# Last attention unit of the second layer: where its transposes, low parts and weight splits stand in each engine's order

### Which function is being tuned?

```python
ada = (timestep_embed @ ada_w + ada_b)[:, None, :]
shift1, scale1, gate1, shift2, scale2, gate2 = jnp.split(ada, 6, axis=-1)
x1 = _ln(x) * (1.0 + scale1) + shift1
qkv = (x1 @ qkv_w + qkv_b).reshape(Bc, Tc, 3, H, DH)      # H = 16, DH = 128
q, k, v = (qkv[:, :, 0], qkv[:, :, 1], qkv[:, :, 2])
attn = softmax(einsum('bthd,bshd->bhts', q, k) * DH ** -0.5)
attn_out = einsum('bhts,bshd->bthd', attn, v).reshape(Bc, Tc, INNER) @ out_w + out_b
x = x + gate1 * attn_out                                  # this is x2 in the kernel
x2 = _ln(x) * (1.0 + scale2) + shift2
h = gelu(x2 @ ffn_w1 + ffn_b1, approximate=False)         # FFN width 1024
x = x + gate2 * (h @ ffn_w2 + ffn_b2)
```

### Which lines change?

In the last unit the four turns of x2 stand at groups 7 to 10 where they stood at 5 to 8, one turn of z2 stands at group 11, and the other three stand around the two products with the values of the unit before. DVE runs the statistics and norms of the four tiles ahead of any modulation; modulations and the low parts of the heads follow in the order of those products, and ACT's copies likewise. The split of the last weight piece goes from the seventh unit to the last, behind the norm chain; on POOL the low parts of FFN slices 0 and 1 go there too. ACT splits FFN slice 5 behind the first two heads and the first two gelus where it came ahead of them, and takes the second gelu ahead of those heads. DVE forms the fifth hidden low part ahead of the modulation of tile 6. No work is added or removed.

```diff
--- before.py
+++ after.py
@@ -367,8 +367,8 @@
         SLICE_SLOT = (2, 4, 5, 0)
         HIDDEN = (6, 7, 2, 3)
         Z2_BANK = (6, 7, 3, 6, 6, 7, 6, 7)
-        X2_BEHIND = (5, 6, 7, 8)
-        Z2_BEHIND = (9, 10, 11)
+        X2_BEHIND = (7, 8, 9, 10)
+        Z2_BEHIND = (11,)
 
         def up_bank(n):
             return 3 - n % 2 if n < MM else 4 + n % 4
@@ -611,10 +611,8 @@
                         inv_root(stat[:, 32 + t:33 + t], bst[:, t, 7:8], 1, 1.0, 1e-6, s_lrstd)
                     if t >= c * CT + 2:
                         mod_lo(t - 2, t - 2, mt[:, t % 2, :], s_xn1_ready)
-            for i in range(RAWS, NP1):
+            for i in range(RAWS, NP1 - 1):
                 piece_lo(NPROJ + i, raw_p[:, i % RAWS, :], i % WSLOTS)
-            for f in range(2):
-                slice_lo(MI + f, f, 4)
             for c in range(CHUNKS):
                 for t in range(c * CT, (c + 1) * CT):
                     pool.wait_ge(s_ln2st, t + 1)
@@ -622,6 +620,9 @@
                 for t in range(c * CT, (c + 1) * CT):
                     mod_lo(TILES + t, t, mt2[:, t % 4, :], s_xn3_ready)
                 if c == 0:
+                    slice_lo(MI, 0, 4)
+                    slice_lo(MI + 1, 1, 4)
+                    piece_lo(NPROJ + NP1 - 1, raw_p[:, (NP1 - 1) % RAWS, :], (NP1 - 1) % WSLOTS)
                     for f in range(2, MM):
                         slice_lo(MI + f, f, 4)
 
@@ -879,8 +880,6 @@
                             slice_hi(MI + k - 2, k - 2, 4)
                         if k in X2_BEHIND:
                             take_x2(X2_BEHIND.index(k))
-                        if k in Z2_BEHIND[1:]:
-                            mod2_hi(Z2_BEHIND.index(k) - 1)
                     act.wait_ge(s_proj1, n + 1)
                     src = ps[:, n % 2, :]
                     if k < 8:
@@ -896,9 +895,6 @@
                         A(v1[:, u % 2, k - 8, :], src, ACT.Copy).then_inc(s_q1_copied, 1)
                 if u == 0:
                     mod_hi(TILES - 1, TILES - 1, mt[:, 1, :])
-                if u == U - 1:
-                    mod2_hi(2)
-
             def take_pv1(u, heads):
                 for h in heads:
                     n = 4 * u + h
@@ -917,13 +913,25 @@
                     take_x1(t)
                 if t >= 1:
                     mod_hi(t - 1, t - 1, mt[:, (t - 1) % 2, :])
-            TAKEN = ((), (6, 7, 8), (9,), (10, 11, 12), (13, 14, 15), (16, 17), (18, 19), ())
+            def last_piece():
+                i = NP1 - 1
+                used_sem, count = piece_free(i)
+                act.wait_ge(used_sem, count)
+                piece_hi(NPROJ + i, i % RAWS, i % WSLOTS)
+
+            TAKEN = ((), (6, 7, 8), (9,), (10, 11, 12), (13, 14, 15), (16, 17), (18,), ())
             for u in range(U):
                 take_proj1(u)
-                if u >= 1:
+                if 1 <= u < U - 1:
                     take_pv1(u - 1, (0, 1))
                 if u == U - 1:
+                    mod2_hi(0)
+                    take_pv1(u - 1, (0,))
+                    mod2_hi(1)
+                    take_pv1(u - 1, (1,))
+                    mod2_hi(2)
                     mod2_hi(3)
+                    last_piece()
                 act.wait_ge(s_s1_shifted, u + 1)
                 A(sm_e[:], sm_s[:], ACT.Exp, scale=DH ** -0.5).then_inc(s_e1, 1)
                 if u >= 1:
@@ -956,11 +964,12 @@
 
             A(junk[:, 0, 0:1], half[:, 0:1], ACT.Gelu)
             act.wait_ge(s_proj1, 12 * U)
-            for f in range(2, 6):
+            for f in range(2, 5):
                 slice_hi(MI + f, f, 4)
             take_ffn(0)
+            take_ffn(1)
             take_pv1(U - 1, (0, 1))
-            take_ffn(1)
+            slice_hi(MI + 5, 5, 4)
             take_pv1(U - 1, (2, 3))
             for f in range(6, MM):
                 slice_hi(MI + f, f, 4)
@@ -1352,8 +1361,13 @@
                 modulate(ps[:, Z2_BANK[t], 0:D], TILES + t, t, mt2[:, t % 4, :], 4, 4, 3, s_xn3_ready)
 
             for u in range(U):
-                if u >= 1:
+                if 1 <= u < U - 1:
                     low_heads(u - 1, (0, 1))
+                if u == U - 1:
+                    low_heads(u - 1, (0,))
+                    modulate2(2)
+                    low_heads(u - 1, (1,))
+                    modulate2(3)
                 softmax1_head(u)
                 if u >= 1:
                     low_heads(u - 1, (2, 3))
@@ -1369,11 +1383,12 @@
                             stats2(t)
                         if 1 <= t <= CT:
                             apply2(t - 1)
-                        if t >= 2:
-                            modulate2(t - 2)
+                    modulate2(0)
+                    modulate2(1)
             hidden_lo(0)
-            low_heads(U - 1, (0, 1))
+            low_heads(U - 1, (0,))
             hidden_lo(1)
+            low_heads(U - 1, (1,))
             low_heads(U - 1, (2, 3))
             add_out(U - 1)
             residual2(1, range(DK))
@@ -1389,8 +1404,8 @@
             modulate2(4)
             apply2(7)
             modulate2(5)
+            hidden_lo(4)
             modulate2(6)
-            hidden_lo(4)
             modulate2(7)
 
             def router_shift(c):
@@ -1871,11 +1886,13 @@
                 if u == 1:
                     pe.wait_ge(s_xn1_ready, TILES)
                     pe.wait_ge(s_xT1_copied, TILES)
+                for h in (0, 1):
+                    if u == U - 1:
+                        turn_z2(1 + h)
+                    if u >= 1:
+                        pv1(u - 1, h)
                 if u == U - 1:
                     turn_z2(CT - 1)
-                if u >= 1:
-                    pv1(u - 1, 0)
-                    pv1(u - 1, 1)
                 if u == 0:
                     pe.wait_ge(s_x1_ready, 4)
                 scores1(u)
```

### Where does the old version spend its time?

The page is one execution under the profiler, slowest core; times in us unless marked ns, Lnnn a source line. Parts: engine busy times, 40 slices in busy tenths (PEclk is TensorE's granted clock), DMA queues, the critical chain, the costliest instruction groups (busy, mean ns, idle before and its releaser), DMA issues.

```text
span 641.7 us, 13476 instructions
## 1 busy us (share of the span) xinstructions
PE 603.3 (94%) x5512; PEld 506.1 (79%) x5512; DVE 381.2 (59%) x672; ACT 341.8 (53%) x860; POOL 208.0 (32%) x218
## 2 busy tenths in 40 slices
PE   4688999999999999999999999999999989899996
PEld 1567888888888888888877878888787868678875
DVE  3589788777876565785765244171424566574543
ACT  2495687767785544553345454454544445456430
POOL 0566343444426503651234040140403233331000
PEclk9588999999999999999999999999999989999989
DMA  8551000000000148355002020111200010200023
GB/s 278 187 229 44 2 2 3 3 2 3 1 2 3 59 131 241 114 180 164 1 2 67 2 98 2 34 56 46 75 25 0 2 34 2 87 12 1 1 67 131
DMA packets 13676, 38.35 MB, mean 60 GB/s; under 512 B 2320, under 2 KB 3856, under 8 KB 13008
## 3 DMA queue, kind: packets, MB, share of 16 engines
q1 hardware_dynamic: 13376, 36.46, 17.8%
q10 hardware_dynamic: 240, 1.05, 0.6%
HBM read 36.39 MB, written 1.11 MB: 58 GB/s over the span
## 4 chain that ended last, share of the span: by engine, by line
PE 76%; DVE 10%; ACT 5%; DMA 3%; issue 2%; SPq 1%; POOL 1%; DVEq 0%; ACTq 0%
PE ps L1471 18%; PE ps L1473 17%; PE ps L1472 17%; PE ps L1589 8%; PE ps L1774 4%; PE ps L1548 2%; DMA xT<-in_x_T 2%; ACT hid L683 2%; PE ps L1762 1%; PE ps L1578 1%; PE ps L1566 1%; PE ps L1500 1%; PE ps L1959 1%; DVE strm_lo L1309 1%; SPq L444 1%
## 5 line engine op out<-in xcount | busy, mean ns | idle before, releaser
L516 POOL TENSOR_TENSOR w_lo<-raw_w,w_hi 128x1024 fp32r<-128x1024 f32 x24 | 58.5, 2457 | 160.7 <-ACT w_hi L652 138.0
L1309 DVE SCALAR_TENSOR_TENSOR strm_lo<-ps,col,strm_hi 128x512 fp32r<-128x512 f32 x32 | 23.9, 751 | 103.1 <-ACT strm_hi L909 102.1
L1471 PE MATMUL ps<-w_hi,act_hi 128*128 128x512 f32 x160 | 66.0, 412 | 5.4 <-DVE act_lo L1061 2.7
L891 ACT ACTIVATE work<-ps,col 128x512 f32<-128x512 f32 x64 | 44.0, 689 | 45.7 <-PE ps L1473 45.6
L1471 PE MATMUL ps<-act_hi,w_hi 128*128 128x512 f32 x160 | 64.3, 402 | 2.0 <-ACT work L891 0.9
L1472 PE MATMUL ps<-w_lo,act_hi 128*128 128x512 f32 x160 | 63.5, 397 | 0.0
L1473 PE MATMUL ps<-w_hi,act_lo 128*128 128x512 f32 x160 | 63.4, 396 | 0.0
L1473 PE MATMUL ps<-act_hi,w_lo 128*128 128x512 f32 x160 | 62.9, 393 | 0.0
L1472 PE MATMUL ps<-act_lo,w_hi 128*128 128x512 f32 x160 | 62.8, 393 | 0.0
L1589 PE MATMUL ps<-raw_w,xT 128*128 128x256 f32 x256 | 61.3, 380 | 0.0
L1589 PEld LDWEIGHTS ps<-raw_w,xT 128*128 128x128 f32 x256 | 46.3, 190 | 5.3
(11 more groups left out here) (197 smaller groups left out, 1447.3 us busy)
## 6 DMA issues: line engine op xcount, KB each, us to landing
raw_w<-in_w_attn SPq DMA_DIRECT2D x20, 512.0 KB, 4.1
raw_s<-in_w_moe SPq DMA_DIRECT2D x11, 384.0 KB, 6.2
work<-comb_dram SPq DMA_DIRECT2D x21, 128.0 KB, 2.9
raw_w<-in_w_qkv SPq DMA_DIRECT2D x4, 512.0 KB, 12.2
raw_w<-in_w_o SPq DMA_DIRECT2D x1, 2048.0 KB, 7.8
work<-comb_dram SPq DMA_DIRECT2D x8, 256.0 KB, 5.7
raw_s<-in_w_ffn SPq DMA_DIRECT2D x8, 256.0 KB, 2.7
bd<-in_w_ada SPq DMA_DIRECT2D x1, 1536.0 KB, 6.4
```

The costliest lines, as they stand in the source:

```text
L516: G.tensor_tensor(flat(w_lo[:, slot]), raw, flat(f32(w_hi[:, slot])), ALU.subtract).then_inc(s_piece_lo, 1)
L891: A(dst[:, h * BANK:(h + 1) * BANK], src, ACT.Identity, bias=c_(b, 4 * j + h)).then_inc(s_q1_copied, 1)
L1309: V.scalar_tensor_tensor(flat(strm_lo[:, n % SS]), ps[:, 4 + n % 2, :], c_("bv", 4 * UNITS[u][0] + h), flat(f32(strm_hi[:, n % SS])), ALU. ...
L1471: mm(dst, ah, bh, start=start and i == 0, stop=False, **flags)
```

### What were the times without the change?

| | before |
|---|---|
| time, median of 3 runs | 646.57 us (644.41 to 647.66) |
| profiled execution, its own time | 643.56 us |
| its span in the trace | 641.7 us |
| PE busy | 603.3 us, 94% of the span |
| PEld / DVE / ACT / POOL busy | 79% / 59% / 53% / 32% |
| chain that ended last: PE, DVE, ACT, DMA | 76%, 10%, 5%, 3% |
| mean granted PE clock | 0.975 of full speed |

### What was predicted before the run?

PE, busy nearly all the time, was taken to bound the kernel. Gains of 4.2 us (x2 wait 2.6, low clock 1.6), 1.0 and 0.8, about 6 us, less 0.7 for new waits, gave 641.2 us, range 638.8 to 643.9.

### What happened to the run time?

Run time went down by 0.99%.

| | before | after |
|---|---|---|
| time, median (range) | 645.49 us (643.39 to 647.75), 6 runs | 638.89 us (634.72 to 640.09), 6 runs |
| ratio, 95% interval | | 0.9901 (0.9872 to 0.9931) |
| profiled execution, its own time | 643.56 us | 637.45 us |
| its span | 641.7 us | 635.1 us |
| PE busy | 603.3 us | 599.4 us |

The kernel became 6.6 us faster (4.5 to 8.3 by the interval of the ratio). Lines of the file moved by the change: L1471 to L1473 of before are L1486 to L1488 of after, L1328 is L1337, L1309 is L1318, L1339 is L1348 and L1815 is L1830.

What follows compares the result with a forecast made beforehand.

Steps and rivals of the forecast that it cites:

- clock term: Last unit, behind PE's stall at the first x2 turn: clock averaging 0.90 over 16.4 us costs 1.6 us, which should vanish.
- With two groups ahead of the turn, the wait for x2 vanishes: First x2 turn, last unit: PE arrives 2.7 us later in its work, at about 520.3; the 2.6 us wait goes.
- FFN slice 5 split behind the first two heads and gelus gives 1.0 us: Heads of the last unit: about half of PE's 1.9 us wait for a head's low part goes, 1.0 us.
- The fifth hidden low part ahead of a modulation gives 0.8 us: Fifth hidden low part: no longer behind a modulation, so PE's 0.8 us wait for it goes.
- 0.7 us taken off for small new waits: Ahead of the last softmax: tightly packed z2 turns, modulations and heads' low parts, plus the weight piece's copy, cost 0.7 us.
- The way to a slower kernel: POOL, slices 0 and 1 some 20 us later: slices 3 and 4 load late, PE stalls, near 650 us; slower: 0.04.

### Why was the prediction right, and which of its steps were not?

The prediction was 641.2 us, faster; measured were 638.89 us against 645.49 us (ratio 0.9901, 0.9872 to 0.9931). Direction and range held, the time by 0.1 us above the range's lower end; the gain was 6.6 us instead of the 5.3 us forecast, and 1.1 us of the miss in the time is the kernel before, whose median was 646.57 us over three runs and 645.49 over six. Its waits were forecast at 3.7 us net and measured at 3.2. Its clock term had the right size by luck, as told below.

**The main cause, outright.** PE waits less in and behind the last attention unit: in the trace the wait for x2 goes from 2.61 us to none, the wait for a head's low part from 1.92 to 0.67, the wait for the fifth hidden low part from 0.81 to none, against one new wait of 1.43 us. That is 3.2 us net, and the parts came back or went away when they were switched: with the turns put back PE waited 1.85 us again and the kernel took 641.12 us; with the later orders put back it waited 2.0 and 0.8 us again and took 642.07 us; with only the turns and the orders around the products changed it took 642.95 us, with only the later orders 640.54 us. The rest goes mostly with PE running less time at 1.2 GHz. In the profiled executions that is two stretches of the kernel before (clock 0.56 and 0.55 from 520.2 to 524 us, 0.64 and 0.51 from 612 to 616 us, 1.7 us each) which the kernel after does not have. Over all runs whose clock was recorded, span times (1 - granted clock) was 16.6 us before (57 runs, taken beside the experiments, standard error 0.4) and 14.3 us after (6 runs, standard error 1.4): some 2.3 us less, with an error of 1.4. With that time taken off, the spans were 626.3 us before and 621.9 us after (standard errors 0.2 and 0.6), 4.4 us less: the 3.2 us of waits, and 1.2 us that they do not account for, about two standard errors. So the waits are shown, the low clock's part is not, and it is open whether the change earned any of it. In three of the ten traces the clock fell near 210 us too, where no edit touches the code and PE's longest wait is 0.6 us, so part of what separates two executions is chance.

**With two groups ahead of the turn, the wait for x2 vanishes: right.** PE reached the turn at 520.5 us, DVE had x2 at 519.8. DVE was 0.4 us earlier than read off, though the engines were some 0.35 us later there: one operation that had taken 1.48 us beside POOL's low parts of the FFN slices took 0.75 us without them. With that move alone in the kernel before, the operation took 0.75 us and the wait was 1.89 us; the time stayed at 645.35 us.

The Trainium skill, "SBUF — State Buffer", section "Who interferes with whom", says that a VectorE operation with both tensor inputs in SBUF contends with GpSimd's reads, and that the one that comes second waits. By that rule the operation, which came at 516.58 us, would wait until POOL's ended at 517.51 us and end near 518.3 us; it ended at 518.06 us, so the trace agrees within 0.2 us. The same instruction took 0.75 us in the kernel after and with that move alone, where POOL stood still beside it.

**1.6 us of low clock hang on that standstill: this step failed as a mechanism.** The kernel after has no low clock there, and the kernel before had lost 1.7 us there, so the amount came in, in these two executions. But a kernel with the same 2.62 us standstill and only the later orders changed kept full clock behind it (1.00 from 520.2 to 524 us). With 17 transposes in the standstill, and with the standstill shortened to 1.89 us, the clock held at the turn and fell behind the next wait, of 2.11 and 2.13 us near 551 us, where the kernel before, after 1.92 us, kept it. The length of a standstill did not decide whether the clock fell. The term should have been a chance for each standstill, not a fixed 1.6 us.

The Trainium skill, "TensorE: Matmul & The Clock Gate", section "What's actually happening", says of the clock's rise that the window in which activity is judged runs freely and does not start with the kernel, so that the place of the rise varies from run to run of one kernel. The traces agree for the falls: the same standstill of 2.6 us, with the same instructions of PE before it, was followed by a clock of 0.55 in one execution and 1.00 in another.

**FFN slice 5 split behind the first two heads and gelus gives 1.0 us: right, slightly small.** The wait for the head's low part shrank by 1.25 us. With the later orders put back it was 2.0 us again.

**The fifth hidden low part ahead of a modulation gives 0.8 us: right.** With that order alone put back the wait was 0.8 us again and the kernel took 639.51 us, 0.6 us more.

**0.7 us taken off for small new waits: half of what it was, and for another reason.** It is one wait of 1.43 us. The prediction looked for it at the last softmax and the weight piece's copy, at which PE's rows show no wait. It is at the first output product of the seventh unit, which writes bank 6, and the fourth turn of z2 lies in bank 6 until its modulation has read it. That modulation now stands behind the low parts of two heads on DVE and ends at 533.70 us; PE was free at 532.4. The code of that product has the semaphore, and the prediction did not follow it. With the fourth turn in another bank the wait was gone and the kernel took 637.00 us (four runs).

**The way to a slower kernel did not come.** The prediction's rival was that later low parts of FFN slices 0 and 1 on POOL hold up the loads of slices 3 and 4 until PE stalls. The low parts of slices 0 and 1 were done at 537.5 us, POOL was ahead of every user, and ACT split slices 2 to 4 in one go at 540.8 us without a wait for a DMA.

**Not in the sum at all:** the low clock at 612 us, 1.7 us in the profile of before. In the ten traces it appears with both orders behind the last unit and with the turns at both places, so it belongs to no single part of the change. It is missing in three: the kernel after, the one with the turns put back, and the one with the fourth turn in its own bank. The sixteen small products of 8 columns 2 to 3 us ahead of it, and the 0.31 us wait before them, are in all ten. What decides it stays open.

### What carries over to other kernels?

Move a late producer's consumer behind work that is ready, by as many groups as the wait is long, and then walk through every semaphore of the products behind it: buffers that the moved chain holds are released later, and here that gave 1.43 of the 2.61 us back until one tile got another bank. Count a standstill of PE by its length, which came back within some 0.2 us (the head's low part in its old order: 1.92 to 2.13 us in five traces), and count the low clock behind it as a chance over many executions, since one trace shows only one draw. Single orders worth 0.6 to 2 us are shown by the trace of waits; medians of six to ten runs, which here spread over 1.5 to 6.6 us, can hardly do it.

### What did the hardware show that was not expected?

- The same standstill, 2.61 and 2.62 us, was followed by a granted clock of 0.55 in one execution and 1.00 in another; one of 1.92 us and one of 2.01 us by full clock, one of 2.11 and one of 2.13 us by about half.
- The clock also fell at 608 to 614 us in seven of the ten profiled kernels, 1.8 to 3.2 us after PE had begun sixteen small products of 8 columns, ahead of which it had stood 0.31 us only; and at 210 to 213 us in three of the ten, where PE's longest wait was 0.6 us. Both places are the same code in all ten.
- A VectorE operation on two tensors in SBUF took 1.48 us while GpSimd formed a low part and 0.75 us without it; the softmax's multiply, 128x512, took 2.28 us beside the weight piece's low part and 0.69 us in the last unit, where GpSimd began only after it had started (kernel after).
